# Perceiver layer on one core: a tile's two batches of squares alternate row halves, with PSUM banks of their own

**Profile.** How to read it: one execution, slowest core, us unless ns; L and a number is a source line. 1 busy time by engine, 2 the same in 40 slices (tenths; PEclk the granted TensorE clock), 3 DMA queues, 4 the chain that set the end, 5 groups by cost and what they waited for, 6 DMA issues and landing times. The chain is left out here.

```text
span 1383.9 us, 25005 instructions
## 1 busy us (share of the span) xinstructions
PE 1319.0 (95%) x8037; PEld 1175.1 (85%) x8037; DVE 965.7 (70%) x1660; ACT 833.3 (60%) x1428; POOL 388.5 (28%) x407
## 2 busy tenths in 40 slices
PE   7999999999999999997999999948999999999995
PEld 7889999999999999986888888836888888888884
DVE  2467777777777777766655666655778888888872
ACT  2368777778787877774322233213666776666662
POOL 2000000000000000001012233242366666666775
PEclk9999999999999999999977789857999999999997
DMA  4688889998999986551000001024555555564540
GB/s 156 198 271 239 247 242 249 248 252 239 246 243 247 249 244 194 171 145 47 1 16 31 30 34 42 31 77 126 157 143 147 146 146 138 134 144 126 146 104 1
DMA packets 105727, 209.20 MB, mean 151 GB/s; under 512 B 20681, under 2 KB 47057, under 8 KB 105682
## 3 DMA queue, kind: packets, MB, share of 16 engines
q1 hardware_dynamic: 79650, 166.78, 39.3%
q0 software_dynamic: 26032, 41.87, 15.3%
HBM read 164.98 MB, written 47.38 MB: 153 GB/s over the span
## 5 line engine op out<-in xcount | busy, mean ns | idle before, releaser
L495 DVE TENSOR_TENSOR n_lo<-n_raw,n_hi 112x1024 fp32r<-112x1024 f32 x128 | 156.2, 1221 | 15.7 <-ACT n_hi L370 15.5
L1686 POOL DMA_INDIRECT out<-e_y,e_token x92 | 155.5, 1690 | 35.6 <-issue 30.9
L1402 POOL DMA_DIRECT2D r_xs<-a_bias_row x47 | 28.7, 611 | 471.2 <-PE ps_s L600 471.2
L633 PE MATMUL ps_m<-v_hi,w_hi 128*128 128x256 f32 x512 | 150.6, 294 | 4.7 <-DVE w_lo L500 4.7
L500 DVE TENSOR_TENSOR w_lo<-ps_v,w_hi 128x512 fp32r<-128x512 f32 x128 | 87.7, 685 | 88.8 <-ACT w_hi L382 88.7
L1755 ACT ACTIVATE stage<-e_ps_u,e_gub 128x512 f32<-128x512 f32 x92 | 63.3, 688 | 137.3 <-PE e_ps_u L1919 121.5
L633 PE MATMUL ps_m<-v_lo,w_hi 128*128 128x256 f32 x512 | 145.1, 283 | 0.0
L633 PE MATMUL ps_m<-v_hi,w_lo 128*128 128x256 f32 x512 | 145.1, 283 | 0.0
L600 PE MATMUL ps_s<-halves,g_hi 128*128 128x404 f32 x512 | 141.5, 357 | 0.2 <-DVE halves L490 0.2
L370 ACT ACTIVATE n_hi<-n_raw 112x1024 fp32r<-112x1024 f32 x128 | 135.0, 1055 | 1.9 <-DMA n_raw<-ctxN 1.9
L490 DVE TENSOR_TENSOR halves<-stage,halves 128x1616 fp32r<-128x1616 f32 x64 | 117.8, 1841 | 15.6 <-ACT halves L363 15.6
(11 more groups left out here) (262 smaller groups left out, 3639.7 us busy)
## 6 DMA issues: line engine op xcount, KB each, us to landing
stage<-ctxT SPq DMA_DIRECT2D x64, 808.0 KB, 6.7
n_raw<-ctxN SPq DMA_DIRECT2D x64, 448.0 KB, 5.9
n_raw<-ctxN SPq DMA_DIRECT2D x64, 384.0 KB, 7.1
r_xs<-a_bias_row POOLq DMA_DIRECT2D x47, 514.0 KB, 4.6
e_gu_raw<-gu SPq DMA_DIRECT2D x46, 512.0 KB, 3.9
e_x_raw<-r_xs SPq DMA_DIRECT2D x23, 514.0 KB, 4.6
e_dn_raw<-dn SPq DMA_DIRECT2D x23, 512.0 KB, 3.3
rows<-ws_w SPq DMA_DIRECT2D x4, 1024.0 KB, 6.5
```

The costliest lines, as they stand in the source:

```text
L495: dve.tensor_tensor(n_lo[b][:, :, :], n_raw[c % 2][:, :, b, :], n_hi[b][:, :, :].bitcast(F32), ALU.subtract).then_inc(n_lo_done, 1)
L633: mm = pe.matmul(ps_m[:, 0:D], x[:, h, k, :, :], y[:, ft, :], start=c == 0 and h == 0 and k == 0 and i == 0, stop=c == CH - 1 and h == 1 a ...
L1686: pool.indirect_dma_start(flat, bass.IndirectOffsetOnAxis(ap=token[u % 4][:, j:j + 1], axis=0), y[u % 2][:, j, :], None, bounds_check=ROWS ...
```

**Old kernel.**

| | us |
|---|---|
| median of 3 runs | 1384.54 (1380.7 to 1384.89) |
| profiled execution, its own time | 1385.61 |
| profiled execution, span | 1383.9 |
| TensorE matmul busy | 1319.0 (95%) |
| TensorE weight load busy (overlaps it) | 1175.1 (85%) |
| VectorE busy | 965.7 (70%) |
| ScalarE busy | 833.3 (60%) |
| GpSimd busy | 388.5 (28%) |

**Computes.**

```python
def _L0_attn_ref(x, Wq, bq, Wk1, bk1, Wk2, bk2, Wv1, bv1, Wv2, bv2, g1, g2, g3, g4, ln_g, ln_b, Wo, bo):
    ...                                   # q, k1, k2, v1, v2 = x + x @ W.T + b, in 16 heads of 16
    S1 = jnp.einsum('bhnd,bhne->bhde', k1, v1) / n
    S2 = jnp.einsum('bhnd,bhne->bhde', k2, v2) / n
    v1m = v1.mean(axis=2, keepdims=True)
    v2m = v2.mean(axis=2, keepdims=True)
    S12 = S1 * S2
    y1 = q @ S1 * v2m
    y2 = S12.sum(axis=2, keepdims=True)
    y3 = q @ S2 * v1m
    y4 = q @ S12
    ...                                   # out = y1 * g1 + y2 * g2 + y3 * g3 + y4 * g4
    return out @ Wo.T + bo                # after a layer norm of out
# beside it, of the third block: logits = x @ router_weight.T + router_bias, and their top 4
```

**Patch.**

- `squares` of both batches become one stage of TensorE's list. Its matmuls alternate between rows 0 to 63 (the first batch) and rows 64 to 127 (the second); each batch has its own bank for squares and its own for means, and its own `sq` tile in SBUF.
- To free banks, the two halves of the keys and values share one bank, so the second half waits until VectorE has read the first. The bank `ps_d` is given up: the turned output goes to the free half of `ps_o`, logits and positions to `ps_x`, the last norm's sums to the second bank of means.
- TensorE's list is put in another order (below): `turned` follows the squares, `projected(0)` alone stands between it and `output`, and `logit` and `position` follow `queries`.
- `mix` alternates the two batches, whose results go to partitions 0 to 63 and 64 to 127.
- On VectorE `logit`, `address` and `rank_sub` move behind `norm_out`, the other ranking steps to the start of the next tick, and `turned` ahead of `projected(0)`.

```diff
-        ps_kv = [pb("ps_kv0"), pb("ps_kv1")]
+        ps_kv = pb("ps_kv")
-        ps_sq = pb("ps_sq")
-        ps_vm = pb("ps_vm")
+        ps_sq = [pb("ps_sq0"), pb("ps_sq1")]
+        ps_vm = [pb("ps_vm0"), pb("ps_vm1")]
-        ps_d = pb("ps_d")
+        ps_d = ps_x
+        norm_bank = ps_vm[1]
...
-            ticks(act, [(4, routed), (1, transposed), (3, norm_mixed), (1, projected(0)), (3, turned),
+            ticks(act, [(4, routed), (1, transposed), (3, norm_mixed), (3, turned), (1, projected(0)),
...
-            ticks(dve, [(3, stats_mixed), (4, routed), (1, transposed), (3, norm_mixed), (2, squares(0)),
-                        (1, projected(0)), (4, logit), (5, address), (3, turned),
-                        (4, rank_sub), (4, split_pieces(dve, experts_weights.gate_up_low)), (2, squares(1)),
-                        (4, rank_beats), (0, norm), (0, last_norm), (4, rank_count), (3, norm_out),
-                        (4, rank_mask), (1, projected(1)), (4, rank_total), (4, rank_slots)], lambda t, p: None)
+            ticks(dve, [(3, stats_mixed), (5, rank_beats), (4, routed), (5, rank_count), (1, transposed),
+                        (5, rank_mask), (3, norm_mixed), (5, rank_total), (5, rank_slots), (2, squares(0)),
+                        (3, turned), (1, projected(0)), (4, split_pieces(dve, experts_weights.gate_up_low)),
+                        (2, squares(1)), (0, norm), (0, last_norm), (3, norm_out), (4, logit), (5, address),
+                        (4, rank_sub), (1, projected(1))], lambda t, p: None)
...
             def routed(t, p):
                 need(pe, "xf", t)
+                need(pe, "lgc", t, back=1)
+                if not (isinstance(t, int) and t < 2):
+                    pe.wait_ge(routing.addressed, t - 1)
...
+            def squares(t, p):
+                need(pe, "kv_l", t, per=2)
+                need(pe, "av", t, back=1, per=2)
...
+                halves_of = [slice(b * S, (b + 1) * S) for b in range(2)]
+                for j in range(2):
+                    for ct in range(DK):
+                        c = slice(ct * P, (ct + 1) * P)
+                        o = (2 * j + ct) * P
+                        for i, (x, y) in enumerate(hi_lo_products(kv_hi[p], kv_lo[p], kv_hi[p], kv_lo[p])):
+                            for b, r in enumerate(halves_of):
+                                pe.matmul(ps_sq[b][:, o:o + P], x[r, 2 - 2 * j, c], y[r, 3 - 2 * j, c],
+                                          start=i == 0, stop=i == 2)
+                for i, x in enumerate((kv_hi[p], kv_lo[p])):
+                    for b, r in enumerate(halves_of):
+                        mm = pe.matmul(ps_vm[b][:, :], mean_of[r, :],
                                        x[r, :, :].rearrange("r (w o) d -> r w o d", o=2)[:, :, 1, :],
                                        start=i == 0, stop=i == 1)
...
             def projected(i):
-                    need(pe, "kv_l", t, back=1, per=2, i=i)
+                    if i:
+                        need(pe, "kv_l", t, per=2, i=0)
+                    else:
+                        need(pe, "kv_l", t, back=1, per=2)
...
             def mix(t, p):
-                for b in range(2):
-                    r = slice(b * S, (b + 1) * S)
-                    for ct in range(DK):
-                        c = slice(ct * P, (ct + 1) * P)
-                        for k in range(3):
+                for ct in range(DK):
+                    c = slice(ct * P, (ct + 1) * P)
+                    for k in range(3):
+                        for b in range(2):
+                            r = slice(b * S, (b + 1) * S)
                             mm = pe.matmul(ps_o[r, c], qv[p][:, k, ct, r], mx[:, b, k, c], start=k == 0,
                                            stop=k == 2)
...
-            ticks(pe, [(4, routed), (1, transposed), (2, squares(0)), (1, projected(0)), (4, logit), (5, position), (3, turned),
-                       (2, squares(1)), (3, output), (1, queries), (1, projected(1)), (0, last_norm),
-                       (2, mix)], last_norm_end)
+            ticks(pe, [(4, routed), (1, transposed), (2, squares), (3, turned), (1, projected(0)),
+                       (3, output), (1, queries), (4, logit), (5, position), (1, projected(1)),
+                       (0, last_norm), (2, mix)], last_norm_end)
```

More of the change, by code:

```diff
@@ L887, in latent_attention @@
         qv = two("qv", [P, 3, DK, P])
-        sq = sb("sq", [P, 2, DK * P])
+        sq = two("sq", [P, 2, DK * P])
         mx = sb("mx", [P, 2, 3, DK * P])
@@ L994, in f @@
                     need(act, "sq", t, back=2, per=2)
-                    high(kv_hi[p][:, 2 * i:2 * i + 2, :], ps_kv[i][:, :].rearrange("p (j d) -> p j d", d=D), "kv_h")
+                    high(kv_hi[p][:, 2 * i:2 * i + 2, :], ps_kv[:, :].rearrange("p (j d) -> p j d", d=D), "kv_h")
                 return f
@@ L1000, in turned @@
                 need(act, "wo", t, back=1)
-                high(ot_hi[:, :, :], ps_d[:, 0:D].rearrange("p (k r) -> p k r", k=DK), "ot_h")
+                high(ot_hi[:, :, :], ps_o[:, D:].rearrange("p (k r) -> p k r", k=DK), "ot_h")
             def queries(ks):
@@ L1026, in last_norm @@
                     if t == 0:
-                        norms.act_a(act, last, ps_d)
+                        norms.act_a(act, last, norm_bank)
                     if t == 1:
-                        norms.act_b(act, last, ps_d)
+                        norms.act_b(act, last, norm_bank)
                     if t == 2:
@@ L1036, in last_norm_end @@
                 if t == 2:
-                    norms.act_d(act, PAIRS - 1, ps_d)
-            ticks(act, [(4, routed), (1, transposed), (3, norm_mixed), (1, projected(0)), (3, turned),
+                    norms.act_d(act, PAIRS - 1, norm_bank)
+            ticks(act, [(4, routed), (1, transposed), (3, norm_mixed), (3, turned), (1, projected(0)),
                         (4, split_pieces(act, experts_weights.gate_up_high)), (0, last_norm), (1, queries((0,))),
@@ L1082, in f @@
                     need(dve, "o", t, back=1)
-                    dve.tensor_tensor(sq[:, :, :].rearrange("p w (c d) -> p (w c) d", d=P),
-                                      ps_sq[:, :].rearrange("p (w d) -> p w d", d=P),
+                    need(dve, "av", t, back=1, per=2, i=b)
+                    dve.tensor_tensor(sq[b][:, :, :].rearrange("p w (c d) -> p (w c) d", d=P),
+                                      ps_sq[b][:, :].rearrange("p (w d) -> p w d", d=P),
                                       wide(mask[:, :].rearrange("p (o d) -> p o d", o=1), [P, 4, P]), ALU.mult)\
@@ L1087, in f @@
                     need(dve, "sm", t, per=2, i=b)
-                    dve.tensor_tensor(mx[:, b, 2, :], sq[:, 0, :], sq[:, 1, :], ALU.mult).then_inc(s["s12"], 1)
-                    dve.tensor_tensor(mx[:, b, 0:2, :], ps_vm[:, :].rearrange("p (w d) -> p w d", w=2), sq[:, :, :],
+                    dve.tensor_tensor(mx[:, b, 2, :], sq[b][:, 0, :], sq[b][:, 1, :], ALU.mult).then_inc(s["s12"], 1)
+                    dve.tensor_tensor(mx[:, b, 0:2, :], ps_vm[b][:, :].rearrange("p (w d) -> p w d", w=2), sq[b][:, :, :],
                                       ALU.mult).then_inc(s["av"], 1)
@@ L1095, in f @@
                     need(dve, "kv_h", t, per=2, i=i)
-                    low(kv_lo[p][:, 2 * i:2 * i + 2, :], ps_kv[i][:, :].rearrange("p (j d) -> p j d", d=D),
+                    low(kv_lo[p][:, 2 * i:2 * i + 2, :], ps_kv[:, :].rearrange("p (j d) -> p j d", d=D),
                         kv_hi[p][:, 2 * i:2 * i + 2, :], "kv_l")
@@ L1151, in turned @@
                 need(dve, "ot_h", t)
-                low(ot_lo[:, :, :], ps_d[:, 0:D].rearrange("p (k r) -> p k r", k=DK), ot_hi[:, :, :], "ot_l")
+                low(ot_lo[:, :, :], ps_o[:, D:].rearrange("p (k r) -> p k r", k=DK), ot_hi[:, :, :], "ot_l")
             def norm(t, p):
@@ L1234, in transposed @@
                 turn(ps_x[:, 0:D], xn, "xt")
[L1236 to L1242, removed]
-                    r = slice(b * S, (b + 1) * S)
-                    for j in range(2):
-                        for ct in range(DK):
-                            c = slice(ct * P, (ct + 1) * P)
[L1247 to L1252, removed]
+            def squares(t, p):
+                need(pe, "kv_l", t, per=2)
+                need(pe, "av", t, back=1, per=2)
+                if isinstance(t, int) and t < 2:
+                    norms.need(pe, ("sd1", "sd2")[t], PAIRS - 1)
+                halves_of = [slice(b * S, (b + 1) * S) for b in range(2)]
[10 more added lines that the diff above has]
+                        mm = pe.matmul(ps_vm[b][:, :], mean_of[r, :],
                                        x[r, :, :].rearrange("r (w o) d -> r w o d", o=2)[:, :, 1, :],
                                        start=i == 0, stop=i == 1)
-                    mm.then_inc(s["sq"], 1)
-                return f
+                        if i:
+                            mm.then_inc(s["sq"], 1)
```

(25 more changed lines are left out.)

**Forecast.** TensorE was taken to bound the stage: 2.0 us freed per tick minus 1.3 us of waits, about 0.75 us with some mix overlap, gives 12 us over 16 ticks. From 1384.5 us it predicted 1372 us, between 1354 and 1388.

**After the run.** The edit saved 4.2% of the run time.

The changed kernel takes 1325.39 us in the median (1324.52 to 1328.27, 4 runs) against 1384.72 us before (1380.7 to 1388.62, 4 runs): a ratio of 0.9575, with a 95% interval from 0.9544 to 0.9607. That is 59 us or 4.3% faster. I had forecast 1372 us, in a range from 1354 to 1388.

A forecast was written before the change was run, and what follows sets the result against it.

The forecast's parts named there:

- TensorE bounds the stage: From 760 to 800 us, matmuls were busy all 40.00 us against 23.20 on VectorE, at a granted clock of 0.78.
- the squares of the two row halves overlap fully: Squares of both batches in a tick: 4.0 us of TensorE becomes about 2.0 us, freeing 2.0 us per tick.
- weight loads might not overlap: Short square matmuls: squares save little, the 0.7 us `output` wait stays, giving 1392 us; slower had chance 0.18.
- The two new waits of TensorE: Each tick: `turned` waits 0.6 us for VectorE's normalised mix, `output` another 0.7 us for the turned tile's low half.
- The mix was left out of the sum: Mix, 38.3 us in 360 matmuls: might give some more; partial overlap only moved 0.7 to about 0.75 us per tick.
- The sum took the clock as it was: Ticks of the stage: granted clock read as 0.78, tick taken as 13.81 us at full clock, no clock gain counted.
- the shared bank of keys and values and the later logits cost nothing: Keys and values bank and logits in each tick: no cost, as their results are in time.

**Why the prediction was wrong.**

**The main cause of the outcome is that matmuls which use different halves of TensorE's array run at the same time: this shortens each tick (one step of the pipeline, 16 in the stage), and TensorE's clock, which fell in most ticks before, then stays at its full level.** With the overlap of the squares and of the mix taken out and all the rest of the change left in, the kernel took 1390.5 us, 1 to 2% more than the kernel before on the same chip (1369.2 us), and a tick at full clock took 13.82 us against 13.81 us before. With only the squares kept apart, by one matmul of 8 columns between the batches, it took 1381.6 us, about 1% more than the kernel before there, where the full change takes 4.3% off (1325.4 us).

- **That TensorE bounds the stage** was right: before, it was busy for 40.00 of 40 us.
- **That the squares of the two row halves overlap fully and free 2.0 us per tick** was right: both took 2.07 us instead of 4.0, a pair of matmuls every 0.11 us. The Trainium skill says the same in "TensorEngine Tiling (Array Packing)", section Tiling Modes: tiles of the array work independently, weight loads and matmuls included. The trace agrees, with the 2.07 us.
- **That weight loads might not overlap and leave a new wait in every tick, for 1392 us**, was my strongest way to a slower kernel. The paired squares rule it out: 64-row matmuls of 128 columns, paced by their loads at 0.11 us each, went at two per 0.11 us.
- **The two new waits of TensorE, put at 0.6 and 0.7 us,** were the right ones, and the second was too large: over 12 ticks they took 0.51 and 0.41 us in the mean, 0.92 us in all instead of 1.3.
- **The mix was left out of the sum, but for 0.05 us.** This step failed. Alternating the two batches, whose results go to different column halves, cut the mix from 2.39 to 1.46 us; with it in turn again, the kernel took 1340.1 us, 14.7 us more. At full clock the tick went from 13.81 to 12.04 us, 1.77 us less where I had kept 0.75; most of that miss is the mix.
- **The sum took the clock as it was.** This step failed worst. I read a granted clock of 0.78 and then counted ticks at full clock. Before, ticks took 16.22 us in the mean and only 13.81 us where the clock stayed full; TensorE fell from its level of 2.4 GHz to that of 1.2 GHz for a stretch in ten of 13 ticks. After, the granted clock is 1.00, the level of 2.4 GHz, in every window from 682 to 840 us, that is until the stage runs out. Over the 13 ticks compared, 13 x (16.22 - 13.81) = 31 us come from the clock and 13 x (13.81 - 12.04) = 23 us from shorter ticks; the ends of the stage and smaller things bring the rest of the 59 us. The 31 us are those of the execution in the trace (1385.6 us). The fastest execution of the kernel before, on another chip, took 1357.9 us, at a mean clock over the whole kernel of 0.968 against 0.947 in the trace; the changed kernel is 32 us faster than that one.
- **That the shared bank of keys and values and the later logits cost nothing** was right: between 690 and 840 us no projection of keys and values waits in TensorE, and the turn of routed rows, which needs the bank that the logits now use, didn't wait for it there either.

**What the clock followed.** Before it fell, TensorE was not idle. In the tick before the change that was looked at, it had run squares of one batch, a projection, logits of 8 columns, turns and squares of the other batch back to back, and fell at about 757.0 us, in the output projection. In these kernels waits did not decide it: a wait of 0.24 to 1.32 us more per tick (0.58 us in the mean) in the kernel before left the clock at 0.83, and the kernel took 1404.4 us; with work put into both waits of the changed kernel, TensorE was busy for 40.00 of 40 us, the clock stayed at 1.00 and the kernel took 1326.8 us. What TensorE runs made the difference. With 9 matmuls of 512 columns added to every tick of the changed kernel the clock stayed at 1.00 and the kernel took 1348.1 us; with 18 matmuls of 8 columns in the same place it was 0.86, and the kernel took 1368.2 us. Four wide matmuls in place of one narrow one between the separated batches of squares raised the clock of the profiled execution from 0.84 to 1.00, and the median of that kernel was 1372.6 instead of 1381.6 us. The Trainium skill, "TensorE: Matmul & The Clock Gate", Part 1, says that the default state is throttled and that "activity releases the throttle". The rows beside it: the granted clock was 0.78 with TensorE busy for 40.00 of 40 us before the change, and 1.00 with TensorE busy for 40.00 of 40 us where the waits were filled, so its busy time alone doesn't tell the two apart.

The overlap of the squares does both things at once. It takes a stretch of 4.0 us that fills half of the array and makes it one of 2.07 us that fills all of it. With the squares merely in turn, in banks of their own, ticks at full clock were still 12.1 us, since the second batch starts early and the waits vanish, but the clock was 0.94 and the kernel took 1338.8 us: beyond the banks, alternating the squares gains clock and hardly anything else. The mix in turn left the clock at 1.00, so what the mix gives is time in the tick alone.

Left open is which property of the stream the clock followed. The added matmuls, wide and narrow, all use 128 rows, so the rows are not what parts those two kernels; their columns and their number (9 and 18, each with its weight load) moved together, and no run moved the rows in use alone. The kernel before spread from 1357.9 to 1387.8 us on one chip, and its time went with the clock: its executions above 1385 us had a mean clock over the whole kernel of 0.946 to 0.949, those below 1360 us one of 0.968 or 0.969. The changed kernel stayed between 1324.5 and 1328.3 us, at 0.971 to 0.975. Why the clock falls more often in one execution than in the next isn't shown.

**What to carry to other kernels.**

Where matmuls use half of the rows or write half of the columns, alternate the two halves. The two row halves had a PSUM bank each here, and the two column halves wrote to different partitions of one bank; both kinds overlapped, even where the matmuls were paced by weight loads. Before costing a change on TensorE, compare the length of a repeated stretch at full clock with its mean: a gap between them is time that a sum of durations leaves out and that a change may win back, as here. Where a stage is busy all the time at a clock below 1.00, look at what TensorE runs there and not at its waits: overlapping the halves brought the clock back here, and one wait more did not.

**What the runs showed of the hardware.**

- The second batch's squares started at 768.98 us while those of the first, ahead of them in the program, were still starting until 769.19 us, by the records of the kernel with the squares in turn. With one full-array matmul of 8 columns between them, the second batch started behind the first's means. The Trainium skill, "TensorE: Matmul & The Clock Gate", Part 3, says that matmuls start and end in program order; these records differ from that for matmuls in different row halves, and they are what counts here.
- Matmuls of 128 x 64 weights that write to different halves of the partitions overlap as well: 24 of them took 1.46 us alternating and 2.39 us in turn.
- Useless work need not make a kernel slower: four wide matmuls per tick, put between the two batches of squares, went with a mean tick of 14.37 us instead of 15.62 us, at a clock of 1.00 instead of 0.84 (profiled executions of 1362.8 and 1383.8 us; the medians are 1372.6 and 1381.6 us).
